# A message-passing kernel: both tiles of every third pair split, the lower part made by GpSimd, the index columns brought by transfers

### What does this kernel compute?

```python
N, E, D, HIDDEN = 3125, 50000, 256, 512
node_i = h[i_idx]; node_j = h[j_idx]
msg_input = concatenate([node_i, node_j, edge_features], axis=-1)    # 50000 x (256 + 256 + 16)
hidden = relu(msg_input @ mW1 + mb1)                                 # 50000 x 512
messages = hidden @ mW2 + mb2
aggregated = segment_sum(messages, i_idx, num_segments=3125)
u = relu(concatenate([h, aggregated], axis=-1) @ uW1 + ub1)
x = x + h + (u @ uW2 + ub2)
```

### What was edited?

In the edge stage every third pair (p = 2, 5, 8, ...) has both of its tiles split. For its first tile ScalarE makes the whole values and an upper part, and GpSimd subtracts one from the other to get the lower part. TensorE does the second tile of such a pair at the pair's usual place, and the first tile one step of its loop later. ScalarE does the second tile's relu ahead of the first's. The two index columns of each row (`keep.cols`), which GpSimd copied out of `rows` four tiles at a time, are brought from device memory by a transfer for every 20 tiles, in pieces of 8 bytes. In later stages three semaphores are replaced by further counts of others that exist (not shown).

```diff
@@ -913,8 +913,10 @@
         BR = 8
         GRP = 8
         QUADS = NT // LC
+        CQ = 5
         OHQ = 4
         WHOLE, SPLIT = 3, 2
+        EVERY, FIRST = 3, 1
         rows = g.sb("rows", [P, LCS, LC, ROW])
         rows_i = rows[:, :, :, :].rearrange("p s t w -> p (s t w)").bitcast(I32).rearrange(
             "p (s t w) -> p s t w", s=LCS, t=LC)
@@ -930,11 +932,13 @@
         whole = g.sb("hid_whole", [P, WHOLE, HID])
         upper = g.sb("hid_upper", [P, SPLIT, HID], F32R)
         lower = g.sb("hid_lower", [P, SPLIT, HID], F32R)
+        first_upper = g.sb("first_upper", [P, FIRST, HID], F32R)
+        first_lower = g.sb("first_lower", [P, FIRST, HID], F32R)
         pT = [g.ps(f"pTurn{n}", [P, 2 * HID], BF16) for n in range(2)]
         pE = [g.ps(f"pEdge{n}", [P, 2 * HID]) for n in range(2)]
         pN = [g.ps(f"pNode{n}", [P, HID]) for n in range(2)]
 
-        cols_copied = g.sem("cols_copied")
+        cols_in = g.sem("cols_in")
         rows_in = [g.sem(f"rows_in{n}") for n in range(LCS)]
         b_in = [g.sem(f"b_in{n}") for n in range(BR)]
         oh_ready = g.sem("oh_ready2")
@@ -945,8 +949,22 @@
         whole_ready = g.sem("whole_ready")
         upper_ready = g.sem("upper_ready")
         lower_ready = g.sem("lower_ready")
+        first_upper_ready = g.sem("first_upper_ready")
+        first_lower_ready = g.sem("first_lower_ready")
+        second_done = g.sem("second_done")
         node_done = g.sem("node_done")
         sums_ready = g.sem("sums_ready")
+
+        def both(p):
+
+            return p % EVERY == EVERY - 1
+
+        def second_used(eng, p):
+
+            if both(p):
+                eng.wait_ge(second_done, p // EVERY + 1)
+            else:
+                eng.wait_ge(node_done, p + 1)
 
         block = stack.enter_context(nc.Block(no_gpsimd_drain=True))
 
@@ -955,23 +973,42 @@
             for m in range(QUADS):
                 if m >= LCS:
                     sp.wait_ge(pre_ready, 2 * (m - LCS + 1))
-                    sp.wait_ge(cols_copied, m - LCS + 1)
                 sp.dma_start(rows[:, m % LCS, :, :], dr.src_list[:, m * LC:(m + 1) * LC, :]
                              ).then_inc(rows_in[m % LCS], 16)
+                if (m + 1) % CQ == 0:
+                    t = (m + 1 - CQ) * LC
+                    sp.dma_start(keep.cols[:, t:t + CQ * LC, :], dr.src_list[:, t:t + CQ * LC, 0:2],
+                                 allow_slow_non_contiguous=True).then_inc(cols_in, 16)
+            sp.wait_ge(cols_in, 16 * (QUADS // CQ))
 
         @block.gpsimd
         def _(pool):
+
+            def first_lower_part(p):
+                k = p // EVERY
+                pool.wait_ge(first_upper_ready, k + 1)
+                pool.wait_ge(whole_ready, p + 1)
+                if k >= FIRST:
+                    pool.wait_ge(node_done, p - FIRST * EVERY + 1)
+                nc.gpsimd.tensor_tensor(first_lower[:, k % FIRST, :], whole[:, p % WHOLE, :],
+                                        first_upper[:, k % FIRST, :].bitcast(F32), ALU.subtract
+                                        ).then_inc(first_lower_ready, 1)
+
             for t in range(NT):
                 m, j = divmod(t, LC)
                 if j == 0:
                     pool.wait_ge(rows_in[m % LCS], 16 * (m // LCS + 1))
-                    nc.gpsimd.tensor_copy(keep.cols[:, t:t + LC, :], rows[:, m % LCS, :, 0:2]).then_inc(cols_copied, 1)
                 if t >= BR:
                     pool.wait_ge(pre_ready, (t - BR) // 2 + 1)
                 nc.gpsimd.indirect_dma_start(
                     brow[:, t % BR, :], None, dr.B,
                     bass.IndirectOffsetOnAxis(ap=rows_i[:, m % LCS, j, 1:2], axis=0)).then_inc(b_in[t % BR], 16)
-            pool.wait_ge(cols_copied, QUADS)
+                p = (t - BR) // 2
+                if t % 2 == 1 and p >= 0 and both(p):
+                    first_lower_part(p)
+            for p in range(PAIRS - BR // 2, PAIRS):
+                if both(p):
+                    first_lower_part(p)
 
         @block.tensor
         def _(pe):
@@ -1007,20 +1044,32 @@
                 q, j = divmod(2 * p, LC)
                 if p >= 2:
                     pe.wait_ge(sums_ready, p)
-                pe.wait_ge(whole_ready, p + 1)
-                mm(pN[p % 2][:, :], oh[:, q % OHQ, j, :].bitcast(F32), whole[:, p % WHOLE, :], start=True, stop=False)
+                if not both(p):
+                    pe.wait_ge(whole_ready, p + 1)
+                    mm(pN[p % 2][:, :], oh[:, q % OHQ, j, :].bitcast(F32), whole[:, p % WHOLE, :], start=True, stop=False)
                 pe.wait_ge(upper_ready, p + 1)
-                mm(pN[p % 2][:, :], oh[:, q % OHQ, j + 1, :], upper[:, p % SPLIT, :], start=False, stop=False)
+                mm(pN[p % 2][:, :], oh[:, q % OHQ, j + 1, :], upper[:, p % SPLIT, :], start=both(p), stop=False)
                 pe.wait_ge(lower_ready, p + 1)
-                mm(pN[p % 2][:, :], oh[:, q % OHQ, j + 1, :], lower[:, p % SPLIT, :], start=False, stop=True
+                mm(pN[p % 2][:, :], oh[:, q % OHQ, j + 1, :], lower[:, p % SPLIT, :], start=False,
+                   stop=not both(p)).then_inc(second_done if both(p) else node_done, 1)
+
+            def first_tile(p):
+                q, j = divmod(2 * p, LC)
+                k = p // EVERY
+                pe.wait_ge(first_upper_ready, k + 1)
+                mm(pN[p % 2][:, :], oh[:, q % OHQ, j, :], first_upper[:, k % FIRST, :], start=False, stop=False)
+                pe.wait_ge(first_lower_ready, k + 1)
+                mm(pN[p % 2][:, :], oh[:, q % OHQ, j, :], first_lower[:, k % FIRST, :], start=False, stop=True
                    ).then_inc(node_done, 1)
 
             pe.wait_ge(sums_ready, 1)
-            for i in range(PAIRS + 3):
+            for i in range(PAIRS + 4):
                 if i < PAIRS:
                     turn(i)
                 if 0 <= i - 1 < PAIRS:
                     edge(i - 1)
+                if 0 <= i - 4 < PAIRS and both(i - 4):
+                    first_tile(i - 4)
                 if 0 <= i - 3 < PAIRS:
                     node(i - 3)
                 if i % GRP == 0 and 0 < i < PAIRS:
@@ -1039,14 +1088,20 @@
                 p = i - 2
                 if p >= 0:
                     act.wait_ge(pre_ready, p + 1)
+                    if p >= SPLIT:
+                        second_used(act, p - SPLIT)
+                    nc.scalar.activation(upper[:, p % SPLIT, :], pre[:, p % 2, HID:2 * HID], ACT.Relu
+                                         ).then_inc(upper_ready, 1)
                     if p >= WHOLE:
                         act.wait_ge(node_done, p - WHOLE + 1)
                     nc.scalar.activation(whole[:, p % WHOLE, :], pre[:, p % 2, 0:HID], ACT.Relu
                                          ).then_inc(whole_ready, 1)
-                    if p >= SPLIT:
-                        act.wait_ge(node_done, p - SPLIT + 1)
-                    nc.scalar.activation(upper[:, p % SPLIT, :], pre[:, p % 2, HID:2 * HID], ACT.Relu
-                                         ).then_inc(upper_ready, 1)
+                    if both(p):
+                        k = p // EVERY
+                        if k >= FIRST:
+                            act.wait_ge(node_done, p - FIRST * EVERY + 1)
+                        nc.scalar.activation(first_upper[:, k % FIRST, :], pre[:, p % 2, 0:HID], ACT.Relu
+                                             ).then_inc(first_upper_ready, 1)
 
         @block.vector
         def _(dve):
@@ -1069,6 +1124,8 @@
                 if p >= 2:
                     dve.wait_ge(whole_ready, p - 1)
                     dve.wait_ge(upper_ready, p - 1)
+                    if both(p - 2):
+                        dve.wait_ge(first_upper_ready, (p - 2) // EVERY + 1)
                     dve.wait_ge(lower_ready, p - 1)
                 at_row = (2 * p) % BR
                 v.tensor_tensor(pre[:, p % 2, :], pE[p % 2][:, :],
@@ -1078,7 +1135,7 @@
             def lower_part(p):
                 dve.wait_ge(upper_ready, p + 1)
                 if p >= SPLIT:
-                    dve.wait_ge(node_done, p - SPLIT + 1)
+                    second_used(dve, p - SPLIT)
                 v.scalar_tensor_tensor(out=lower[:, p % SPLIT, :], in0=pre[:, p % 2, HID:2 * HID], scalar=0.0,
                                        in1=upper[:, p % SPLIT, :].bitcast(F32), op0=ALU.max, op1=ALU.subtract
                                        ).then_inc(lower_ready, 1)
```

More of the change, by code:

```diff
@@ L54 @@
 LC = 4
-assert NT % LC == 0
+assert NT % (5 * LC) == 0
 CHUNK = 512
@@ L1174, in build_and_update @@
         c_out = [g.sem(f"c_out{n}") for n in range(OUTS)]
-        deg_turned = g.sem("deg_turned")
         deg_copied = g.sem("deg_copied")
         pair_w_ready = g.sem("pair_w_ready")
-        deg_done = g.sem("deg_done3")
         w_in = g.sem("w_in3")
@@ L1258, in _ @@
                                 ).then_inc(steps_ready, 1)
-            dve.wait_ge(deg_turned, 1)
```

(16 more changed lines are left out.)

### Where does the old version spend its time?

The page is one execution under the profiler, slowest core; times in us unless marked ns, Lnnn a source line. Parts: engine busy times, 40 slices in busy tenths (PEclk is TensorE's granted clock), DMA queues, the critical chain, the costliest instruction groups (busy, mean ns, idle before and its releaser), DMA issues. The chain is left out here.

```text
span 2127.1 us, 34119 instructions
## 1 busy us (share of the span) xinstructions
PE 1855.9 (87%) x8860; PEld 1251.0 (59%) x8860; DVE 1542.0 (72%) x4318; ACT 795.8 (37%) x1973; POOL 1241.1 (58%) x1461
## 2 busy tenths in 40 slices
PE   4577877776399999999999979999969999999999
PEld 3344444444255555555555546666647788788777
DVE  7877777776399998899889968998977345345333
ACT  0122222222255555555555536655662112113000
POOL 2777777777787777777777739999978000000000
PEclk7677777777699999999999979999999999999999
DMA  5111111211366666666666762212235233233333
GB/s 157 39 55 55 51 56 57 64 56 51 97 201 191 191 189 190 187 189 191 190 189 188 179 201 68 69 63 66 70 110 148 90 119 119 89 120 119 90 119 105
DMA packets 181733, 254.09 MB, mean 119 GB/s; under 512 B 29276, under 2 KB 144793, under 8 KB 181546
## 3 DMA queue, kind: packets, MB, share of 16 engines
q0 software_dynamic: 47888, 126.25, 21.6%
q1 hardware_dynamic: 104728, 102.31, 15.6%
q10 hardware_dynamic: 28930, 23.35, 3.4%
HBM read 202.35 MB, written 49.37 MB: 118 GB/s over the span
## 5 line engine op out<-in xcount | busy, mean ns | idle before, releaser
L971 POOL DMA_INDIRECT brow<-B_rows,rows x440 | 463.7, 1054 | 179.3 <-DVE pre L1074 110.2
L372 POOL DMA_INDIRECT src_list<-ring,ring_row x392 | 399.2, 1018 | 153.6 <-issue 118.0
L1870 PE MATMUL pO<-F,y 128*128 128x512 f32 x1728 | 435.2, 405 | 8.1 <-DVE y L1695 4.9
L1870 PEld LDWEIGHTS pO<-F,y 128*128 128x128 f32 x1728 | 326.0, 189 | 86.9 <-DVE y L1695 5.2
L1002 PE MATMUL pEdge<-A,turned 128*128 x880 | 334.4, 491 | 0.0
L1074 DVE TENSOR_TENSOR pre<-pEdge,brow 128x1024 f32<-128x1024 f32 x220 | 268.9, 1222 | 51.0 <-PE pEdge L1002 42.4
L1230 POOL TENSOR_SCALAR src_oh<-iota,src_s 128x128 bf16<-128x128 bf16 x426 | 281.7, 677 | 24.7 <-PE pC L1401 23.5
L1011 PE MATMUL pNode<-hid_whole,oh 128*128 128x512 f32 x440 | 227.7, 599 | 20.9 <-DVE sums L1092 20.9
L1691 DVE CAST F<-raw 128x512 fp32r<-128x512 uint16 x432 | 173.2, 439 | 64.3 <-PE pO L1870 60.6
L1036 ACT ACTIVATE turned<-pTurn 128x256 fp32r<-128x256 bf16 x220 | 84.8, 386 | 305.5 <-PE pTurn L990 305.5
L1275 DVE TENSOR_SCALAR dst_oh<-iota_cw,dst_s 128x458 bf16<-128x458 f16 x568 | 187.5, 377 | 0.0
(11 more groups left out here) (290 smaller groups left out, 3038.7 us busy)
## 6 DMA issues: line engine op xcount, KB each, us to landing
raw<-C_rows SPq DMA_DIRECT2D x71, 768.0 KB, 4.4
C_rows<-c_rows ACTq DMA_DIRECT2D x175, 114.5 KB, 1.7
rows<-src_list SPq DMA_DIRECT2D x110, 100.0 KB, 2.8
brow<-B_rows,rows POOLq DMA_INDIRECT x440, 3.8
U_parts<-part_u SPq DMA_DIRECT2D x25, 256.0 KB, 2.1
B_rows<-bst SPq DMA_DIRECT2D x25, 256.0 KB, 2.1
src_list<-ring,ring_row POOLq DMA_INDIRECT x392
sums<-U_parts SPq DMA_DIRECT2D x17, 256.0 KB, 6.5
```

The costliest lines, as they stand in the source:

```text
L372: nc.gpsimd.indirect_dma_start(dr.src_list[:, :, :].rearrange("p t w -> (p t) w"), bass.IndirectOffsetOnAxis(ap=ring_row[:, k % RING, t:t ...
L971: nc.gpsimd.indirect_dma_start(brow[:, t % BR, :], None, dr.B, bass.IndirectOffsetOnAxis(ap=rows_i[:, m % LCS, j, 1:2], axis=0)).then_inc( ...
L1870: last = mm(pO[m % 2][half][:, :], y[:, win, part, half * P:(half + 1) * P], F[:, n % FS, :], start=(win == 0 and part == 0), stop=False)
```

### How long did it take before?

| | |
|---|---|
| time, median of 3 runs | 2127.99 us (2127.71 to 2130.08) |
| the profiled execution | 2128.96 us, span 2127.1 us |
| TensorE busy | 1855.9 us (87%) |
| VectorE busy | 1542.0 us (72%) |
| GpSimd busy | 1241.1 us (58%) |
| ScalarE busy | 795.8 us (37%) |
| packets of all transfers | 181733, 254.09 MB |

### What was expected?

The prediction took the edge stage's bound to turn from TensorE to GpSimd, at 3.2 us a pair; 0.15 us more over 220 pairs adds 32 us to the kernel before, giving 2160 us, range 2104 to 2186 us.

### Did it help?

Slower: a run takes 1.0% more time than it did.

The changed kernel takes 2149.66 us in the median of 8 runs (2146.32 to 2158.88), the kernel before 2129.04 us beside it (2124.97 to 2132.43). The ratio is 1.0105, with a 95% interval from 1.0086 to 1.0124: about 1% slower.

What follows compares the result with a forecast made beforehand.

Steps and rivals of the forecast that it cites:

- the pace goes from TensorE to GpSimd, 3.2 us a pair: Edge stage: gathers plus subtraction make GpSimd the slowest engine, 0.15 us more a pair, adding 32 us over 220 pairs.
- VectorE's 2.74 us a pair: Edge stage: VectorE's instructions fill 2.74 us of a 3.06 us pair, so it would permit most of TensorE's gain.
- TensorE saves 31 us: Edge stage: splitting the first tile takes two passes instead of four, saving 0.43 us every third pair, 73 times.
- The column transfers cost nothing: 56,320 pieces of 8 bytes replace 110 copies; counted as nothing since gathers are asked four pairs ahead, only widening the range.
- ScalarE has room for the third relu: Edge stage: the third relu on ScalarE fits into its idle time; no cost counted.
- The forecast's strongest way to the other side: Edge stage: subtraction near 1 us or cheaper unwaited gathers, GpSimd keeps up, TensorE's 31 us kept: 2097 us; faster 0.27.

### Why was the prediction right, and where its reason failed?

The forecast was slower, 2160 us, from 2104 to 2186; 2149.66 us came out. The direction and roughly the size were right, but the mechanism was the wrong one, so the number came out near by luck: the forecast had GpSimd's own work as the new pace (32 us more), and what was measured is a price that it didn't have, less a gain on TensorE that it had taken for hidden.

**The main cause.** In the edge stage GpSimd's new subtraction and `hid_lower`, the instruction with which VectorE makes the lower part of each pair's second tile, can't run side by side. Both read the on-chip memory, VectorE with both of its operands there, and VectorE's instruction stands still until the subtraction is through: in all 71 meetings it ended 0.55 to 0.56 us after it. With the change these 71 `hid_lower` took 1.29 us on average instead of 0.68, 43 us of VectorE's time, and TensorE waited for VectorE's sums. The runs price it: with GpSimd's subtraction left out and the rest of the change kept, the kernel took 2109.5 us; with a memset nearly as long in its place, which reads nothing, 2116.9 us; with a copy as long, which reads one operand, 2157.2 us; with the subtraction, 2149.7 us. With the subtraction alone and TensorE's work as before, it took 2169.2 us, 38 us over the kernel before. Each against the kernel before that ran beside it, the kernel without the subtraction is 21.8 us faster (2109.5 against 2131.2) and the changed kernel 20.6 us slower (2149.7 against 2129.0). So TensorE's gain is 21.8 us and the price of the subtraction 42 us. The load on GpSimd alone is at most 17 us of this price: 7 us by the memset, and up to 10 us for the 0.13 us that each of the 73 subtractions is longer.

The Trainium skill, page "SBUF — State Buffer", section "Who interferes with whom", states this rule: "A DVE instruction with two SBUF inputs contends with a GpSimd instruction that reads SBUF", and not with one that only writes there. By that rule, the trace agrees: the memset left `hid_lower` at 0.68 us in 72 meetings, the copy did not, and `pre`, with one operand from PSUM, kept 1.22 us in all of its 71 meetings with a subtraction.

**The step that failed: the pace goes from TensorE to GpSimd, 3.2 us a pair.** The forecast let GpSimd become the slowest engine. It took six gathers at 8.2 us in all and a subtraction at 1.4 to 1.8 us for every three pairs. The subtraction took 1.30 us, just under the estimate. The gathers were over-priced: of their mean of 1051 ns a part is waiting. Undisturbed, a gather takes 0.95 us and 0.30 us pass to the next (starts at 1002.33, 1003.58, 1004.83, 1006.08 in the changed kernel). Three pairs in which only one gather was longer (1.23 us) take 8.98 us, from the subtraction at 1016.76 to the next at 1025.74. That is 2.99 us a pair, less than the 3.05 that a pair lasted before. GpSimd could have kept up by its own work, and the run with the memset shows it: GpSimd as busy as in the changed kernel (80.85 us of 100, against 81.50), with waits for `pre` as short (11.7 us of 550, against 9.0), and the time 14 us under before. So an engine that waits for nearly nothing need not set the pace. In the changed kernel part of its busy time was standing still, too: 146 of 440 gathers started inside a `hid_lower` and took 1.27 us instead of 0.95. And little waited for it: from 700 to 1250 us no `pre` waited for a gather, and TensorE's weight loads waited 11.9 us for GpSimd's lower part, against 60.6 us (53.8 and 6.8) for VectorE's `sums`.

**The step that was left out: what GpSimd's subtraction does to VectorE.** In the forecast the price of an instruction was taken from its own engine alone. VectorE's 2.74 us a pair were called enough room, and nothing was said of its instructions getting longer. A trace of the kernel before showed the mark already, in the other direction. First GpSimd:

```profile
1002.91 1.17 POOL L971 DMA_INDIRECT brow<-B_rows,rows  x1 [0.31 <-DVE pre L1074]
1004.39 0.95 POOL L971 DMA_INDIRECT brow<-B_rows,rows  x1 [0.30 <-issue]
```

Then VectorE:

```profile
1002.56 0.68 DVE L1082 SCALAR_TENSOR_TENSOR hid_lower<-pre,hid_upper 128x512 fp32r<-128x512 f32 x1
1003.15 0.74 DVE L1092 SCALAR_TENSOR_TENSOR sums<-sums,going_on,pNode 128x512 f32 x1
```

The gather that starts inside `hid_lower` takes 1.17 us, the next 0.95: the surplus of 0.22 us is about the time until VectorE goes on to `sums`. Of the 440 gathers 212 started so, with 1.17 us on average. A `hid_lower` that started inside a gather was no longer for it (0.68 us).

**TensorE saves 31 us.** The forecast took 0.43 us off every third pair. The mechanism was right, the size too large: 21.8 us were measured, with the subtraction left out. TensorE saved its passes, but a short pair of it then meets VectorE. In that run its weight loads waited 44.2 us for VectorE's `sums` from 700 us to the end of the stage, where they had waited 26.9 us in the kernel before. The time from one `pre` to the next fell to 2.39 us at some pairs and no lower, and where the one-hots stand between it was 3.00 us in the median, with one below 2.99. That is VectorE's own work: 1.14 for `pre`, 0.60 for `hid_lower`, 0.66 for `sums`, 2.40 us from start to start, and 0.60 more with the one-hots. A mean of 2.74 us busy a pair left room on average and not pair by pair. That this is all of the missing 9 us was argued from these intervals and not run.

**The column transfers cost nothing.** Right: 1.0004 (0.999 to 1.0018) with them alone. They moved the share of the DMA engines' time only from 0.68 to 0.72, and the gathers, asked for four pairs ahead, took it.

**ScalarE has room for the third relu.** Right in every trace: it still waits for TensorE's turned tiles (204.5 us of 550 in the changed kernel), and the kernel is faster with that relu once the subtraction is gone.

**The forecast's strongest way to the other side: GpSimd keeps up, TensorE's gain is kept, 2097 us.** GpSimd did keep up in the run with the memset (2116.9 us), and the changed kernel was slow for a reason that this sentence didn't have.

### What carries over to other kernels?

Before work is moved to an idle GpSimd, look at what VectorE does at the same time: if it has instructions with both operands in the on-chip memory, each GpSimd instruction that reads there can stop one of them for its whole length, whatever tiles they use, as here. Price such a move by both engines' lengths, not by GpSimd's free time. And when a group's mean grows without a change of its own, split it by what ran beside it: 0.68 and 1.29 us told what the mean of 873 ns hid.

### What did the runs show of the hardware?

- While a subtraction on GpSimd runs, VectorE's `hid_lower` stands still, and its record counts the standing as busy. With a subtraction whose result nobody used, on other tiles than VectorE's, `hid_lower` took 1.69 us on average in 49 meetings and `oh` (the one-hots, two operands in on-chip memory as well) 2.06 us in 12.
- The order of the recorded starts doesn't decide it. In that run VectorE's record started first in 33 of the 61 meetings; its instruction was the one stretched (1.87 to 2.12 us), and the subtraction kept 1.29 us. With gathers it is the other way round: one that starts inside a `hid_lower` is longer, and a `hid_lower` that starts inside a gather is not (0.68 us in 100 cases of the run without the subtraction).
- The instructions of VectorE that were stretched have two operands in on-chip memory; `sums` and `pre` have one in PSUM and were never longer (0.74 and 1.22 us). On GpSimd's side one operand read is enough (copy 1.23 us, kernel 2157.2 us), and writing alone does nothing (memset 1.17 us, kernel 2116.9 us).
- An indirect gather of GpSimd that starts inside a `hid_lower` is held: 0.95 us alone, 1.17 us on average so in the kernel before, 1.27 us on average and up to 1.47 us in the changed one.
- 22 transfers of 2,560 pieces of 8 bytes, beside traffic that fills two thirds of the DMA engines' time (0.68), changed the kernel's time by 0.04%, within the interval (0.999 to 1.0018).
